# Sync queue of the node stage in another order: loads three parts ahead of the stores

**Trace summary.** The page is one execution under the profiler, slowest core; times in us unless marked ns, Lnnn a source line. Parts: engine busy times, 40 slices in busy tenths (PEclk is TensorE's granted clock), DMA queues, the critical chain, the costliest instruction groups (busy, mean ns, idle before and its releaser), DMA issues. The chain is left out here.

```text
span 1417.9 us, 21487 instructions
## 1 busy us (share of the span) xinstructions
PE 1156.3 (82%) x4757; PEld 520.1 (37%) x4757; DVE 778.4 (55%) x2205; ACT 676.7 (48%) x1668; POOL 766.5 (54%) x649
## 2 busy tenths in 40 slices
PE   5476778777989144797999999999989899699996
PEld 4343433333666112333222222222233333255554
DVE  7498889887433224411555555555556466323344
ACT  2355554444333022344667776777778688211000
POOL 0288888878887200014677777777766564203222
PEclk9788798789999676898999999999999899899998
DMA  9677877768776554437788888888999787001000
GB/s 343 235 119 122 134 125 123 115 100 127 119 118 98 135 174 145 163 134 244 223 259 252 250 252 265 263 263 262 261 275 271 224 266 227 22 15 37 25 15 32
DMA packets 134058, 242.17 MB, mean 171 GB/s; under 512 B 23492, under 2 KB 72005, under 8 KB 133148
## 3 DMA queue, kind: packets, MB, share of 16 engines
q0 software_dynamic: 62512, 136.01, 41.4%
q1 hardware_dynamic: 70444, 94.28, 22.0%
q10 hardware_dynamic: 960, 10.35, 1.8%
HBM read 184.00 MB, written 56.56 MB: 170 GB/s over the span
## 5 line engine op out<-in xcount | busy, mean ns | idle before, releaser
L1429 PE MATMUL ps_p_ma<-rhs_ma,lhs_ma 97*128 97x512 f32 x784 | 406.0, 627 | 40.6 <-DVE gatA L1280 18.0
L1207 POOL DMA_INDIRECT gatA<-A_scratch,sci x324 | 310.1, 957 | 200.0 <-PE ps_a_ma L1440 84.2
L828 POOL DMA_INDIRECT table_scratch<-msg_q,idx_q x204 | 329.7, 1616 | 90.7 <-issue 55.8
L1366 ACT ACTIVATE gatA<-gatA 128x512 f32<-128x512 f32 x324 | 200.3, 618 | 125.8 <-DVE gatA L1280 125.8
L1280 DVE TENSOR_TENSOR gatA<-ps_p_ma,gatA 128x512 f32<-128x512 f32 x324 | 214.7, 681 | 59.9 <-PE ps_p_ma L1429 59.7
L1429 PEld LDWEIGHTS ps_p_ma<-rhs_ma,lhs_ma 97*128 97x128 f32 x784 | 122.3, 191 | 279.1 <-issue 180.5
L748 PE MATMUL ps_k_d<-kr_d,lw_d 128*128 128x250 f32 (+3 forms) x376 | 154.3, 527 | 66.2 <-DVE M L606 41.8
L1298 DVE TENSOR_TENSOR M<-ps_t_ma,M 128x128 f32 x264 | 75.2, 285 | 135.3 <-PE ps_t_ma L1448 131.0
L1356 ACT ACTIVATE lhs_ma<-drow_ma,nwin 32x128 f32<-32x128 int32 (+1 forms) x264 | 116.0, 439 | 9.0 <-DMA drow_ma<-in_dst_row 8.9
L748 PEld LDWEIGHTS ps_k_d<-kr_d,lw_d 128*128 128x128 f32 x376 | 71.5, 223 | 123.3 <-issue 66.3
L1440 PE MATMUL ps_a_ma<-gatA,hot_ma 128*32 128x512 f32 x648 | 101.3, 607 | 3.0 <-ACT gatA L1366 3.0
(11 more groups left out here) (154 smaller groups left out, 1523.3 us busy)
## 6 DMA issues: line engine op xcount, KB each, us to landing
rhs_ma<-B_scratch SPq DMA_DIRECT2D x264, 64.0 KB
srow_q<-in_src_row SPq DMA_DIRECT2D x51, 256.0 KB
lhs_ma<-in_eaT SPq DMA_DIRECT2D x98, 128.0 KB, 4.2
table_scratch<-M ACTq DMA_DIRECT2D x3, 3328.0 KB, 16.2
win_q<-xk_scratch SPq DMA_DIRECT2D x204, 32.0 KB
A_scratch<-wts SPq DMA_DIRECT2D x25, 256.0 KB, 2.0
B_scratch<-wts SPq DMA_DIRECT2D x25, 256.0 KB, 4.5
drow_ma<-in_dst_row SPq DMA_DIRECT2D x98, 64.0 KB
```

The costliest lines, as they stand in the source:

```text
L828: pool.indirect_dma_start(table[table_of[i]][:, :], bass.IndirectOffsetOnAxis(ap=idx[:, s:s + 1], axis=0), msg[:, s, :], None, compute_op= ...
L1207: pool.indirect_dma_start(gat(t), None, A_d[:, :], bass.IndirectOffsetOnAxis(ap=sci[:, t:t + 1], axis=0)).then_inc(m_gat[t % NGAT], 16)
L1366: act.activation(gat(t), gat(t), ACT.Relu).then_inc(m_relu, 1)
L1429: pe.matmul(ps_p[:, t % 4, :], lhs[0:SW + EA + 1, t % (4 * NQ), :], rhs[0:SW + EA + 1, b % 8, :], start=True, stop=True).then_inc(m_prod, 1)
```

**Starting point.**

| what | before |
|---|---|
| median of 3 runs | 1422.27 us (1420.61 to 1426.5) |
| profiled execution, its own time | 1419.72 us |
| its span in the trace | 1417.9 us |
| PE busy | 1156.3 us (82%) |
| DVE busy | 778.4 us (55%) |
| ACT busy | 676.7 us (48%) |
| POOL busy | 766.5 us (54%) |

**Computes.**

```python
agg = segment_sum(edge_weight[:, None] * x[src], dst, 3125)
x1 = layernorm(x + relu(agg @ K + b0))
m = relu(concat([x1[src], x1[dst], edge_attr]) @ eW1 + eb1) @ eW2 + eb2
agg2 = segment_sum(m, dst, 3125)
h_upd = relu(concat([x1, agg2]) @ nW1 + nb1) @ nW2 + nb2
out = layernorm(x1 + layer_norm(x1 + h_upd, gamma, beta))
```

**Change tried.** The first pass of the Sync queue issues the loads of parts 0 to 4 before anything else; the loads of parts 5 and 6 come ahead of the store of the first A block of parts 2 and 3. The loads of edge weights, target rows and edge features move from behind the third part to ahead of the third store of B, which follows the store of A7. A load of part c still waits until the sums of part c-2 are done. Nothing is added or taken away on any engine.

```diff
--- before.py
+++ after.py
@@ -1136,18 +1136,18 @@
                                          ).then_inc(m_ea[k % NQ], 16)
 
                         if first_pass:
-                            chunk(0)
-                            chunk(1)
-                            chunk(2)
-                            edge_weights()
-                            for k in range(NQ):
-                                if k < ND_Q:
-                                    dst_rows(k)
-                                features(k)
+                            for c in range(5):
+                                chunk(c)
                             for i, (z, b) in enumerate(ab_ops):
                                 c = part_of[b]
-                                if z == "A" and b == parts[c][0] and 1 <= c < NPC - 2:
-                                    chunk(c + 2)
+                                if z == "A" and b == parts[c][0] and 2 <= c < NPC - 3:
+                                    chunk(c + 3)
+                                if z == "B" and b == 2:
+                                    edge_weights()
+                                    for k in range(NQ):
+                                        if k < ND_Q:
+                                            dst_rows(k)
+                                        features(k)
                                 sp.wait_ge(n_ev, i + 1)
                                 sp.dma_start((A_d if z == "A" else B_d)[b * P:(b + 1) * P, :], ring[:, i % NR, :]).then_inc(n_st[i % NR], 16)
                             for r in range(NR):
```

**After the run.** The edit saved 2.8% of the run time.

The changed kernel takes 1381.84 us (median of 4 runs, 1378.52 to 1383.69) against 1421.44 us before (4 runs on the same chip): ratio 0.9719, with a 95% interval of 0.9677 to 0.976. That is 39.6 us less. The span of the profiled execution is 1376.7 us against 1417.9.

What follows compares the result with a forecast made beforehand. The prediction took the node stage (479 to 622 us) as setting the end, with VectorE starved by loads and TensorE waiting; 1422.3 - 43 (earlier last transposes) + 2 (stalls and sharing) = 1381 us, range 1373 to 1396.

Steps and rivals of the forecast that it cites:

- they repeat this: Node stage, parts after 3: each load again held in the queue, its sums and the shift releasing TensorE late.
- the last transposes: End of the node stage on TensorE: they come near 579.5 instead of 622.36, 43 us less.
- first step: Node stage: load of part 3 lands near 500, sums start 12 us earlier, shift near 505, block 3 transposed near 506.
- unbroken pace of 3.49 us a block: TensorE in the node stage: unblocked from block 3 to 24, 21 steps taking 73.3 us.
- The sum: Whole kernel: 1422.3 - 43 + 2 = 1381 us.
- 2 us allowed for stalls: Sync queue: 2 us for moved issues holding back stores after block 7 and loads and stores sharing transfer engines.
- The edge weights: Sync queue: issues of weights, rows and features (487.99 to 499.73), then block 0's store, stand ahead of part 3's load.
- The rival: Stores of A queue behind 7 MB of early loads and moved weights; gathers later, about 1430 us; slower: chance 0.01.

**Why the prediction was right.**

The forecast was 1381 us, in a range of 1373 to 1396, and faster with a chance of 0.96. Measured were 1381.84 us against 1421.44.

**The main cause.** The 39.6 us are waits for loads that no longer reach TensorE, and the slower clock that followed each of them; no work was taken away. The node stage works on 25 blocks of nodes in seven parts, and each part has to be loaded, summed and given its shift (a term of the norm) before its blocks go on to TensorE, whose products A and B are stored by the same queue that loads. Before the change each load from part 3 on was held in the Sync queue behind a store that could not go before the preceding load had landed and been summed. The chain is: load of part c+1, its sums on VectorE, the shift of part c issued behind those sums, normalizing on ScalarE, the evacuation behind it in ScalarE's queue, the store, and behind that the load of part c+2. The transfer of nearly 10 us a part stood in full in every turn, and TensorE ran dry. Issuing the loads three parts ahead opens this circle: in the old one every load waited for the load before it, in the new one only for the load before that. Two kernels show it from both sides. With the Sync queue left untouched and only the shift issued ahead of the next sums, the kernel took 1384.62 us, nearly the whole gain. With both cuts together it took 1370.98 us, and not the 1345 to 1355 us that two separate gains would give. The prediction had the load behind the store, and the sums ahead of the shift, for part 3. Of the later parts it said only that they repeat this; that one circle ties them together is what these kernels added.

**The place where the time went.** I had said that the last transposes would come 43 us earlier, by a first step to block 3 and then an unbroken pace of 3.49 us a block. Counted from the stage's first load issue (479.06 and 482.59 us), block 3 came after 29.6 us instead of 38.9, and block 24 after 102.8 instead of 143.3: 40.5 us less, 9.3 up to block 3 and 31.2 behind it. The pace was exactly 3.49 us. About 21 us of the 31.2 are TensorE's gaps ahead of blocks 6, 10 and 15 (10.88, 8.98 and 3.85 us, less the 2.3 us that the same three blocks wait after the change). The rest is slower products and transposes behind the gaps: the granted clock, as a share of full speed, of the stretches from 520 to 580 us was 0.76 to 0.84 before and 1.00 after, and eight products behind a gap took 6.18 us instead of 3.60. The sum had this in it without naming it, since it went by the pace of an unbroken stretch.

**What was off by a little.** I put block 3 at 506 us, and it came at 512.20. Of these 6 us, 3.5 are a later start of the whole stage in this execution, which is none of the change's doing: nothing ahead of the stage differs in the seven kernels, and they start it between 479.06 and 485.03 us. The other 2.7 lie in TensorE. The shift was issued at 508.82, but ScalarE normalizes block 3 only behind the evacuation of A1, and that waited for TensorE's products for A1 (after the change):

```profile
507.67 3.35 PE L1405 MATMUL ps_p_ma<-wab,aggd 128*128 128x512 f32 x4
...
511.06 0.59 ACT L1335 COPY wts<-ps_p_ma 128x512 f32<-128x512 f32 x1 [2.77 <-PE ps_p_ma L1405]
511.54 0.60 ACT L1324 ACTIVATE M<-M,shift_ma,rstd_ma 128x256 f32<-128x256 f32 x1
```

These four products took 3.35 us against 1.88 later, and the granted clock from 507.6 to 511.0 us was 0.55, so nearly all of them ran at the lower of TensorE's two levels (1.2 GHz). What limited the first step was TensorE's slow start and no longer the load. Against that, the time from block 24 to the start of the last stage was 602.4 us before and 598.7 after; the other five kernels had 597.2 to 599.9 us, so the 602.4 belongs to that one execution. The later start and the longer rest of the execution before nearly cancel in the spans. In the sum itself the first step was put 2.7 us too large, and the 2 us allowed for stalls were not needed; these two cancel as well. So the agreement within 1 us is partly luck.

**The edge weights.** The prediction named their issues first among what held back the load of part 3, ahead of the store of A0, the first block. With the old order of the loads that was wrong: moving the weights alone gave a ratio of 1.0005 (0.9981 to 1.0028), for the queue then waited for A0's evacuation (504.91 us in that kernel) with nothing to do. Only once the loads go ahead of A0's store do the weights matter: put back behind the load of part 2, they made block 3 come 36.3 us after the stage's start instead of 29.6, and the time was 1389.07 us.

**The stall of the stores.** I allowed 2 us for the moved issues and for loads and stores sharing the transfer engines. The Sync queue was taken by the weights, rows and features from 532.72 to 544.58 us, the stores caught up by 549.9, and TensorE's steps stayed at 3.49 us throughout: the ring of six slots took it all. Four blocks bring six evacuations, so the ring lasts 13.97 us, against 11.9 us of burst. In the kernel with both cuts the same burst made ScalarE wait 2.38 us for a store of B to land and one step of TensorE 0.6 us longer, so there was little room left. The rival, a ring that stays full for over 43 us, never began, though the transfer share reached 1.02 and 340 GB/s between 520 and 540 us.

**A limit of the reading.** With the extra lead for part 3 alone the kernel took 1405.49 us, so the lead has to be kept up for every part: part 3's wait fell to 2.18 us, and the three later ones were 12 to 15 us again.

Before the change the Sync queue stood at a store until 522.8 us and issued the load behind it at 522.83, while the transfer engines were busy for only 0.44 of the time from 500 to 520 us. The Trainium skill, page "DMA: Bandwidth & Descriptors", section "Anatomy of one DMA — SWDGE (gpsimd) path", says that a wait on a semaphore happens on the issuing sequencer before dispatch and that the transfer engines themselves do not wait. The section is about transfers issued from GpSimd, but the trace agrees with it for this load of the Sync queue, which was held at issue. The Trainium skill, page "TensorE: Matmul & The Clock Gate", section "Part 1: The HAM clock gate", gives 1.2 GHz to an idle array and 2.4 GHz to a busy one; the traces agree, with a granted clock of 0.50 at the stage's start and 1.00 once the gaps are gone.

**What to carry to other kernels.**

Where one in-order queue carries both loads and stores, write down for each load which store stands ahead of it, and follow that store back through every engine's own order. If the path meets the previous load, the transfer is serial however many buffers there are, and the circle can be cut at any of its places: here more lead in the Sync queue saved about 40 us, an earlier shift on VectorE 35, and both together 51. Then ask which place is the cheaper one, and whether anything else that stands in the queue, like the weights here, matters before that cut or only after it.

**What the runs showed of the hardware.**

- The cost of a gap on TensorE went beyond its length: the first eight products after a gap of 10.88 us took 6.18 us instead of 3.60. Of the 31.2 us gained behind block 3, about 9 were of this kind. The amount varies: with the extra lead for part 3 alone, the eight products after gaps of 11.00 and 9.26 us took 4.82 and 5.02 us.
- Loads and stores together moved 340 GB/s for 20 us, at a transfer share of 1.02, and TensorE's pace did not suffer.
